# Convolution edges on one core: projection ahead of the one-hot sum, operands moved from PSUM to SBUF, sums taken three steps later

## What was changed

TensorE now does the weights of step m+1 first and the sum of step m-1 second. VectorE reads y straight from the loaded ring in SBUF (the copy into PSUM and its semaphore go), writes `minus` to SBUF, and reads `iota` from the constants in SBUF. Banks 4 to 7 hold sums in turn, VectorE adds a sum three steps later instead of two, and TensorE waits for the addition four sums back instead of two. The loads of a step wait for one more semaphore.

```diff
@@ -1182,19 +1182,16 @@
         node = [node_ring[:, u] for u in range(8)]
         prod = [sb(f"prod{u}", [P, 4, 480]) for u in range(2)]
         plain = [sb(f"plain{u}", [P, 4, P]) for u in range(4)]
-        diag, plus = sb("diag", [P, 4, 3, CV]), sb("plus", [P, 4, 3, CV])
+        diag, plus, minus = sb("diag", [P, 4, 3, CV]), sb("plus", [P, 4, 3, CV]), sb("minus", [P, 4, 3, CV])
         cross, dot = sb("cross", [P, 4, 3, CV]), sb("dot", [P, 4, CV])
         loaded, gathered = ([sem(f"{x}{u}") for u in range(8)] for x in ("loaded", "gathered"))
-        may_gather, iota_done, raw_done, outer_done, cross_done, plain_done, turned_y, dot_done, prod_done = (sem(x) for x in (
-            "may_gather", "iota_done", "raw_done", "outer_done", "cross_done", "plain_done", "turned_y", "dot_done", "prod_done"))
+        may_gather, raw_done, outer_done, cross_done, plain_done, dot_done, prod_done = (sem(x) for x in (
+            "may_gather", "raw_done", "outer_done", "cross_done", "plain_done", "dot_done", "prod_done"))
         scaled, weights, summed, added = (sem(x) for x in ("scaled", "weights", "summed", "added"))
 
         b_w = [psum[:, 2 * u:2 * u + 2, :].rearrange("p b (k c) -> p (b k) c", k=2)[:, :, 0:WW] for u in range(2)]
-        b_a = [banks[4 + u][:, 0:384] for u in range(2)]
-
-        minus = banks[6][:, 0:384].rearrange("p (k x c) -> p k x c", k=4, x=3)
-        yp = [banks[6][:, 384 + 24 * u:408 + 24 * u].rearrange("p (k j) -> p k j", k=4) for u in range(2)]
-        iota = banks[7][:, 0:P]
+        b_a = [banks[4 + u][:, 0:384] for u in range(4)]
+        iota = w("iota")
 
         def comps(x):
             return x.rearrange("p k (x c) -> p k x c", c=CV)
@@ -1204,7 +1201,7 @@
             def _(sp):
                 def body(t):
 
-                    step_loads(sp, t, g["step_s"], ((scaled, t.n - 7), (weights, t.n - 7), (plain_done, t.n - 7)),
+                    step_loads(sp, t, g["step_s"], ((scaled, t.n - 7), (weights, t.n - 7), (plain_done, t.n - 7), (outer_done, t.n - 7)),
                                ((idx[t.slot8][:, :], io["eidx"], loaded[t.slot8]),
                                 (y[t.slot8][:, :, :].rearrange("p k j -> p (k j)"), io["ey6"], loaded[t.slot8]),
                                 (query[t.slot8][:, :], io["query"], loaded[t.slot8])))
@@ -1224,8 +1221,6 @@
 
             @block.vector
             def _(dve):
-                dve.tensor_copy(iota, w("iota")).then_inc(iota_done, 1)
-                dve.wait_ge(iota_done, 1)
                 three = [P, 4, 3, CV]
 
                 def body(m):
@@ -1240,20 +1235,19 @@
                                           here[:, :, 0:CS].unsqueeze(2).to_broadcast([P, 4, 2, CS]), ALU.mult)
                         dve.tensor_tensor(comps(raw[t.slot][:, :, 0:96]), bank[:, :, P:160].unsqueeze(2).to_broadcast(three),
                                           comps(here[:, :, CS:C]), ALU.mult).then_inc(raw_done, 1)
-                        dve.wait_ge(turned_y, t.n + 1)
                         wait(dve, cross_done, t.n)
                         wait(dve, dot_done, t.n)
-                        for d, out in enumerate((diag[:, :, :, :], plus[:, :, :, :], minus)):
-                            ins = dve.tensor_tensor(out, comps(here[:, :, CS:C]),
-                                                    yp[t.slot][:, :, 1 + d:4 + d].unsqueeze(3).to_broadcast(three), ALU.mult)
+                        for d, out in enumerate((diag, plus, minus)):
+                            ins = dve.tensor_tensor(out[:, :, :, :], comps(here[:, :, CS:C]),
+                                                    y[t.slot8][:, :, 1 + d:4 + d].unsqueeze(3).to_broadcast(three), ALU.mult)
                         ins.then_inc(outer_done, 1)
-                    t = m + -2
+                    t = m + -3
                     if t.inside(STEPS):
                         b = dve.value_load(g["step_b"][0:1, bass.ds(t.n, 1)], min_val=0, max_val=BLOCKS - 1)
                         there = agg[:, bass.ds(b, 1), :].rearrange("p a c -> p (a c)")
                         dve.wait_ge(summed, t.n + 1)
                         wait(dve, added, t.n)
-                        dve.tensor_tensor(there, there, b_a[t.slot], ALU.add).then_inc(added, 1)
+                        dve.tensor_tensor(there, there, b_a[t.slot4], ALU.add).then_inc(added, 1)
                     t = m
                     if t.inside(STEPS):
                         dve.wait_ge(outer_done, t.n + 1)
@@ -1264,8 +1258,6 @@
                     t = m + 1
                     if t.inside(STEPS):
                         dve.wait_ge(loaded[t.slot8], 48 * (t.eighth + 1))
-                        wait(dve, outer_done, t.n - 1)
-                        dve.tensor_copy(yp[t.slot], y[t.slot8][:, :, :]).then_inc(turned_y, 1)
                         wait(dve, summed, t.n - 3)
                         dve.scalar_tensor_tensor(plain[t.slot4][:, :, :], iota.unsqueeze(1).to_broadcast([P, 4, P]),
                                                  g["block128"][:, bass.ds(t.n, 1)],
@@ -1280,7 +1272,7 @@
                                           bank[:, :, 160:192].unsqueeze(2).to_broadcast(three), cross[:, :, :, :], ALU.mult)
                         dve.wait_ge(dot_done, t.n + 1)
                         dve.tensor_tensor(out[:, :, 160:192], bank[:, :, 192:WW], dot[:, :, :], ALU.mult).then_inc(prod_done, 1)
-                loop(dve, body, -1, STEPS + 2, STEPS)
+                loop(dve, body, -1, STEPS + 3, STEPS)
 
             @block.scalar
             def _(act):
@@ -1299,19 +1291,6 @@
             @block.tensor
             def _(pe):
                 def body(m):
-                    t = m + -1
-                    if t.inside(STEPS):
-                        pe.wait_ge(plain_done, t.n + 1)
-                        pe.wait_ge(scaled, t.n + 1)
-                        pe.wait_ge(prod_done, t.n + 1)
-                        wait(pe, added, t.n - 1)
-                        for k in range(4):
-                            pe.matmul(b_a[t.slot], plain[t.slot4][:, k, :], prod[t.slot][:, k, 96:480], start=(k == 0), stop=False,
-                                      skip_group_check=True)
-                            ins = pe.matmul(b_a[t.slot][:, 96:384].rearrange("p (x c) -> p x c", x=3)[:, :, CS:96],
-                                            plain[t.slot4][:, k, :], prod[t.slot][:, k, 0:96].rearrange("p (x c) -> p x c", x=3),
-                                            start=False, stop=(k == 3), skip_group_check=True)
-                        ins.then_inc(summed, 1)
                     t = m + 1
                     if t.inside(STEPS):
                         pe.wait_ge(loaded[t.slot8], 48 * (t.eighth + 1))
@@ -1321,6 +1300,19 @@
                             ins = pe.matmul(b_w[t.slot][:, k, :], query[t.slot8][q:q + CS, e:e + P], w("tp")[q:q + CS, :],
                                             start=True, stop=True)
                         ins.then_inc(weights, 1)
+                    t = m + -1
+                    if t.inside(STEPS):
+                        pe.wait_ge(plain_done, t.n + 1)
+                        pe.wait_ge(scaled, t.n + 1)
+                        pe.wait_ge(prod_done, t.n + 1)
+                        wait(pe, added, t.n - 3)
+                        for k in range(4):
+                            pe.matmul(b_a[t.slot4], plain[t.slot4][:, k, :], prod[t.slot][:, k, 96:480], start=(k == 0), stop=False,
+                                      skip_group_check=True)
+                            ins = pe.matmul(b_a[t.slot4][:, 96:384].rearrange("p (x c) -> p x c", x=3)[:, :, CS:96],
+                                            plain[t.slot4][:, k, :], prod[t.slot][:, k, 0:96].rearrange("p (x c) -> p x c", x=3),
+                                            start=False, stop=(k == 3), skip_group_check=True)
+                        ins.then_inc(summed, 1)
                 loop(pe, body, -1, STEPS + 1, STEPS)
```

## What the kernel has to compute

```python
h_s, h_v = _irreps_linear(s_in, v_in, lin1_w0, lin1_w1)      # per node
es, ev = h_s[edge_src], h_v[edge_src]                        # gathered by edge
w = edge_query @ tp_weight                                   # (E,64) @ (64,224)
w0, w1, w2a, w2b, w3 = (w[:, :64], w[:, 64:128], w[:, 128:160], w[:, 160:192], w[:, 192:224])
sh_s, sh_v = edge_sh[:, 0:1], edge_sh[:, 1:4]                # y
out0 = w0 * es * sh_s
out1 = (w1 * es)[:, :, None] * sh_v[:, None, :]
out2 = 2.0 ** (-0.5) * (w2a * sh_s)[:, :, None] * ev + 0.5 * w2b[:, :, None] * jnp.cross(ev, sh_v[:, None, :])
out3 = 3.0 ** (-0.5) * w3 * jnp.sum(ev * sh_v[:, None, :], axis=-1)
edge_x = jnp.concatenate([out0, out1, out2, out3], axis=1)   # 384 columns
agg = jax.ops.segment_sum(edge_x, edge_dst, num_segments=n)
```

## Where the time went without the edit

| | |
|---|---|
| Time, median of 3 | 8985.05 us |
| Span of the profiled execution, which is longer | 10660.5 us |
| PE busy | 8220.6 us (77%) |
| VectorE (DVE) busy | 7345.3 us (69%) |
| GpSimd (POOL) busy | 6540.1 us (61%) |
| ScalarE (ACT) busy | 5219.9 us (49%) |
| Granted TensorE clock, 9000 to 9200 us, in the stage | 0.89 |

### Profiler output for the unedited kernel

The page is one execution under the profiler, slowest core; times in us unless marked ns, Lnnn a source line. Parts: engine busy times, 40 slices in busy tenths (PEclk is TensorE's granted clock), DMA queues, the critical chain, the costliest instruction groups (busy, mean ns, idle before and its releaser), DMA issues. The chain is left out here.

```text
span 10660.5 us, 201713 instructions
## 1 busy us (share of the span) xinstructions
PE 8220.6 (77%) x48227; PEld 6787.4 (64%) x48227; DVE 7345.3 (69%) x18210; ACT 5219.9 (49%) x17382; POOL 6540.1 (61%) x5953
## 2 busy tenths in 40 slices
PE   6887788888888888887888847787777777777777
PEld 4777777777777777777777746665444544444445
DVE  5666677676667666666776765555777777777778
ACT  2444455454545445554554521123555555555555
POOL 4766677677667666766776537753555555555553
PEclk6888888888888888888898879986888888888888
DMA  3433334333334333333333336642222222222222
GB/s 96 82 76 75 77 81 81 75 79 78 78 77 81 77 76 77 77 77 77 80 81 77 69 107 177 177 119 55 65 66 66 67 66 65 67 66 66 65 66 54
DMA packets 1010124, 857.46 MB, mean 80 GB/s; under 512 B 478992, under 2 KB 817552, under 8 KB 1009296
## 3 DMA queue, kind: packets, MB, share of 16 engines
q0 software_dynamic: 397056, 413.20, 20.9%
q1 hardware_dynamic: 612176, 437.39, 14.4%
q10 hardware_dynamic: 576, 4.01, 0.1%
HBM read 705.56 MB, written 148.44 MB: 80 GB/s over the span
## 5 line engine op out<-in xcount | busy, mean ns | idle before, releaser
L473 POOL DMA_INDIRECT ae_msg<-tab_dst,ae_idx x1616 | 2543.5, 1574 | 492.2 <-issue 491.3
L1220 POOL DMA_INDIRECT agg<-tab_conv,ce_idx x1808 | 1713.8, 948 | 1714.8 <-DMA agg<-in_query 985.7
L1309 PE MATMUL psum<-ce_prod,ce_plain 128*128 128x384 f32 x3616 | 1795.7, 583 | 885.3 <-DVE ce_prod L1282 513.5
L465 POOL DMA_INDIRECT ae_msg<-tab_src,ae_idx x1616 | 1604.0, 993 | 1385.7 <-DMA ae_idx<-in_eidx 944.9
L1294 ACT ACTIVATE ce_prod<-ce_raw,ce_y 128x64 f32<-128x64 f32 x5424 | 1468.7, 335 | 5.3 <-issue 5.3
L1292 ACT ACTIVATE ce_prod<-ce_raw,ce_y 128x160 f32<-128x160 f32 x1808 | 756.8, 419 | 1361.2 <-DVE ce_raw L1241 888.3
L628 PE MATMUL psum<-pack_sb,ae_first_t 128*128 128x200 f32 x3232 | 1050.6, 413 | 400.5 <-issue 173.7
L1309 PEld LDWEIGHTS psum<-ce_prod,ce_plain 128*128 128x128 f32 x3616 | 637.1, 220 | 1027.3 <-DVE ce_plain L1270 594.7
L638 PE MATMUL psum<-pack_sb,ae_second_t 128*128 128x96 f32 x3232 | 753.1, 319 | 677.5 <-issue 332.9
L508 DVE TENSOR_TENSOR agg<-ae_mapped,agg 128x512 f32<-128x512 f32 x404 | 280.1, 693 | 1341.0 <-ACT ae_mapped L701 898.6
L1311 PEld LDWEIGHTS psum<-ce_prod,ce_plain 128*128 128x128 f32 x3616 | 785.4, 217 | 599.0 <-issue 217.2
(11 more groups left out here) (214 smaller groups left out, 19925.0 us busy)
## 6 DMA issues: line engine op xcount, KB each, us to landing
ag_val<-h_dram SPq DMA_DIRECT2D x452, 320.0 KB, 3.2
h_dram<-ae_hout SPq DMA_DIRECT2D x404, 320.0 KB
agg<-in_query SPq DMA_DIRECT2D x452, 128.0 KB
ae_rin<-in_rin SPq DMA_DIRECT2D x404, 128.0 KB
agg<-tab_conv,ce_idx POOLq DMA_INDIRECT x1808
ae_msg<-tab_src,ae_idx POOLq DMA_INDIRECT x1616
ae_msg<-tab_dst,ae_idx POOLq DMA_INDIRECT x1616
ag_idx<-in_eidx SPq DMA_DIRECT2D x452, 4.0 KB, 2.7
```

Of the source, the lines that this page charges most:

```text
L465: pool.indirect_dma_start(msg[t.slot8][:, k, :], None, g["tab_src"], bass.IndirectOffsetOnAxis(ap=idx[t.slot4][:, k:k + 1], axis=0))\
L473: pool.indirect_dma_start(msg[t.slot8][:, k, :], None, g["tab_dst"], bass.IndirectOffsetOnAxis(ap=idx[t.slot4][:, 4 + k:5 + k], axis=0), c ...
L1220: pool.indirect_dma_start(node[t.slot8][:, k, :], None, g["tab_conv"], bass.IndirectOffsetOnAxis(ap=idx[t.slot8][:, k:k + 1], axis=0))\
L1309: pe.matmul(b_a[t.slot], plain[t.slot4][:, k, :], prod[t.slot][:, k, 96:480], start=(k == 0), stop=False, skip_group_check=True)
```

## Timing with the edit

The edit hardly moved the run time (-0.27%).

The changed kernel takes 8960.51 us (median of 9 runs, 8957.37 to 8962.01), the kernel before 8984.32 us (median of 9, 8981.36 to 8988.7). The ratio is 0.9973, with a 95% interval of 0.9964 to 0.9981, so 23.8 us were won. The forecast was 8900 us, a gain of 85 us.

The account below looks back on a forecast made before the run. VectorE was taken to set the pace whenever nothing else is late. From 8985 us, 36 us for the copy and 50 us for the weights' order were subtracted, giving 8899, predicted as 8900 us, 8 times in 10 between 8780 and 8985.

Parts of the forecast that it names:

- the right side: Whole kernel: faster, with chance 0.77, against 0.1 for within 0.2% and 0.13 for slower.
- The price of the copy: VectorE's stream: removing the copy of y, about 0.08 us in each of 452 steps, wins 36 us.
- The wait for the weights: VectorE's first product: weights first in TensorE's stream win a quarter of 211 us of waiting, about 50 us.
- The waits for data: VectorE's first product: waits for data from DMA, 421.2 us in the profiled execution, stay.
- Operands in SBUF: VectorE's products, subtractions and comparison: taking both inputs from SBUF was counted as nothing.
- Contention with GpSimd, the way to a slower kernel: VectorE's two-SBUF operations and GpSimd's descriptor work delay each other 0.2 us per step: about 9040 us; slower had chance 0.13.
- The forecast's evidence against contention: Earlier stage: a two-SBUF operation took 0.69 us; the gather behind it began on time and took 1.55 us.
- The additions three steps later, over four banks: TensorE's sum starts about 1 us later; the third step of delay and four banks cover that, without idling VectorE.

## Afterwards

### Why the prediction had the right side and the wrong size

**The main cause of the gain** is the copy of y, which left VectorE's stream. VectorE is busy without a gap in this stage, so each step lasts as long as its instructions need one after another. The distances between starts, averaged over 111 to 113 steps between 7000 and 7600 us of each trace, add up (gain = 452 steps x the difference to before):

| Kernel | step, us | gain by steps | gain measured |
|---|---|---|---|
| before, traced again | 5.354 | | |
| TensorE's order alone | 5.354 | 0 us | 0.1 us |
| minus and iota in SBUF alone | 5.367 | -5.9 us | -3.6 us |
| copy out, y from SBUF, alone | 5.283 | 32.1 us | 32.8 us |
| all operands, old order and banks | 5.295 | 26.7 us | 26.2 us |
| the whole change | 5.299 | 24.9 us | 23.8 us |

With the copy left out and y read from SBUF, and nothing else changed, the kernel took 8949.93 us against 8982.74 us of before; with TensorE's order alone changed it took 8982.61 us.

**The price of the copy: right.** The forecast put its place in VectorE's stream at 0.08 us of the 0.19 us it lasts, 36 us in all. The trace of before taken again gives 0.085 us from its start to the next (mean of 111), 452 x 0.085 = 38 us.

**The wait for the weights: the step that failed.** The forecast took 211 us of waiting of VectorE for TensorE from the trace and counted a quarter of it, 50 us, as won by the new order. Nothing was there to be won. That trace was of an execution of 10660.5 us, against 8985 us timed; it had steps of 7.25 us on average and a granted clock of 0.89 in the stage (7600 to 9200 us). The second trace of the same kernel has 5.354 us per step, a clock of 1.00, and no wait for the weights: second in the order, they end 0.29 us on average before they are read. The waits for data, which the forecast took to stay (421.2 us in the disturbed trace), were not there either: one of 6.4 us is left. The forecast did suspect the longer execution, but discounted the wait by a guess. The undisturbed steps in the same trace gave the answer: where VectorE ran without idle, a step took 5.34 us with the old order, so that order did not hold it up, and the waits had to be sought in the 19% of extra span.

**Operands in SBUF: counted as nothing, they cost about 0.03 us a step.** Set against the second trace of before, the three products after the change take 0.013 us more of the stream in sum, the two subtractions 0.009 us, and all other instructions together about 0.008 us: 452 x 0.03 = 14 us given back out of 38. That is 24 us left, which is what was measured (23.8 us). The two parts apart say the same: y in SBUF without its copy gave back 0.014 us of the 0.085 us, and minus and iota in SBUF alone cost 0.013 us, 0.027 us together. The forecast judged an instruction with two inputs from SBUF, in an earlier stage, by its duration of 0.69 us, rounded to 0.01 us: too coarse for the 3 to 5 ns that such an instruction costs here. The Trainium skill, Perfetto Trace Analysis, section Optimizing Scalar/DVE Operations, gives VectorE's access overhead as about 60 ns on SBUF and 125 ns on PSUM; the trace does not show such a difference between starts: with y in PSUM the first of the three products has 0.461 us to the next start, with y in SBUF 0.466 us.

**Contention with GpSimd, the way to a slower kernel: gathers changed, but off the path.** The forecast feared that VectorE's instructions with two inputs from SBUF and GpSimd's descriptor work would hold each other up by 0.2 us a step, and gave 9040 us for that; its sum, 8985 - 36 + 90, left out the 50 us that the forecast itself counted for the order; with them it gives 8989 us, about the time of before. VectorE lost 0.03 us a step. On GpSimd, with these operands in SBUF, one gather of four takes 1.24 us instead of 0.95 us:

```profile
7600.50 0.95 POOL L1217 DMA_INDIRECT agg<-tab_conv,ce_idx  x1 [0.30 <-issue]
7601.75 1.24 POOL L1217 DMA_INDIRECT agg<-tab_conv,ce_idx  x1 [0.30 <-issue]
7603.29 0.95 POOL L1217 DMA_INDIRECT agg<-tab_conv,ce_idx  x1 [0.30 <-issue]
```

Four gathers that start 1.25 us apart would make 5.0 us a step; with one at 1.54 us they make 5.29 us, just VectorE's step. In the second trace of before the gathers take 0.95 us and GpSimd spends the rest of VectorE's step idle between them (0.62 us instead of 0.30 us before the one at 7603.72 us). So the longer gather fills time that was idle before, and VectorE waited for gathered rows only 7.5 us in the whole stage. What the gather would cost if GpSimd had no time to spare is not shown. The forecast's evidence against contention could not decide it: the gather at 3014.76 us of the earlier stage began after the instruction with two inputs from SBUF (3013.91 us, 0.69 us long) had ended. The one that did lie over it is the second of these, and it is as long as the first, beside which VectorE was idle:

```profile
3010.99 1.58 POOL L473 DMA_INDIRECT ae_msg<-tab_dst,ae_idx  x1 [0.30 <-issue]
3012.87 1.58 POOL L473 DMA_INDIRECT ae_msg<-tab_dst,ae_idx  x1 [0.30 <-issue]
```

The Trainium skill, SBUF — State Buffer, section Who interferes with whom, says that a VectorE instruction with two SBUF inputs contends with a GpSimd instruction that reads SBUF, not with one that only writes it, and it infers that a tensor_tensor leaves the generation of descriptors alone. The trace of the changed kernel agrees in part: the gather at 7601.75 us lies over such instructions and is longer, but the gather at 7600.50 us overlaps the product at 7600.69 us and takes 0.95 us as before. With y alone in SBUF, where the three products, all tensor_tensor, are what changed to two SBUF inputs, one gather of four took 1.23 us, which speaks against the inference, though which instruction lengthened it is not shown.

**The additions three steps later, over four banks: right that they cost nothing, and worth nothing either.** With two banks, two steps and the old order the operands alone took 8956.52 us, against 8960.51 us of the whole change measured with other runs of before; the intervals of the two ratios overlap, and the steps, 5.295 and 5.299 us, differ by 2 us over the stage.

### What to carry to other kernels

Compare the span of the profiled execution with the timed runs before adding up its waits. If it is longer, read the step from stretches without idle, and count a wait only if the timed runs are longer than such steps explain; better, profile the kernel once more. Where one engine never idles, price a change by the distance between starts in that engine's stream, and expect nothing from another engine's order as long as its results are there before they are read (here 0.29 us before).

### What the hardware showed that was not expected

- A copy of 24 elements per partition lasts 0.18 to 0.51 us in the records of the different traces and takes 0.085 us of a full stream; the record's duration of one instruction differs between traces of like kernels (a product of 384 elements 0.54 us in one, 0.59 and 0.88 us in others) while the distance to the next start stays at 0.46 to 0.47 us. So a duration in one trace could not be set against one in another.
- Where any of y, minus and iota lay in SBUF, one gather of four grew to 1.23, 1.24 or 1.31 us, and each time GpSimd's step came out as VectorE's (5.28, 5.30, 5.37 us). With all three in PSUM the gathers stay at 0.95 us and GpSimd is idle for the rest of the step. Which instruction of VectorE lengthens the gather, if it is one, and why only one of four, was not tried.
- What disturbed the first profiled execution of before was not found; it did not return in six further profiled executions of the stage.
